# A recommendation network on one core: early stages in another order, dense products ahead of time, one feature buffer

### Which function is being tuned?

```python
def _mlp(x, Ws, bs):
    for W, b in zip(Ws, bs):
        x = jax.nn.relu(x @ W + b)
    return x
dense_out = _mlp(dense, [bw0, bw1, bw2], [bb0, bb1, bb2])           # dense (512, 13), widths 512, 256, 128
sparse_embeds = emb_tables[jnp.arange(26)[None, :], sparse]         # 26 tables of 12500 x 128, indices (512, 26)
features = jnp.concatenate([dense_out[:, None, :], sparse_embeds], axis=1)
inter = jnp.einsum('bnd,bmd->bnm', features, features)
interacted = inter[:, _TRIU[0], _TRIU[1]]                           # 351 pairs
concat = jnp.concatenate([dense_out, interacted], axis=-1)
out = _mlp(concat, [tw0, tw1, tw2, tw3, tw4], [tb0, tb1, tb2, tb3, tb4])   # widths 1024, 1024, 512, 256, 1
return out.squeeze(-1)
```

### Which lines change?

- A new stage ZD multiplies the dense block (t = 0 of layer 0) of tiles 1 to 3 ahead of time, in six groups of three matmuls that go through the four psT banks; ScalarE or VectorE copies each into `zD`. Layer 0 of those tiles then begins at t = 1, and its stage Z adds `zD`. Dhi and Dlo take space with the early tensors.
- FT has one buffer in place of two: the feature copies of a half tile wait for the gram of the half tile before. The ring of gathered rows has 19 places in place of 20.
- Only half tile 1 has its gram split in GL and GH; half tile 3 had it too.
- The list up to the first layer products is reordered. The bottom network's B1 and B2 are cut into parts set between weight pieces, with G2 and BD for their ScalarE parts; piece 11 moves ahead of tile 0's products. The list of every tile is changed in details.
- `wide` (biases and last weights, broadcast) is loaded after the low pairs of half tile 1, and no longer ahead of the last weight pieces.
- In the last tile the layer of 256 outputs begins with its bias as a matmul by a row of ones and is done in parts (MP).
- VIA_PSUM is 17, so all 17 weight pieces still take stage W; a stage R without PSUM is there and not used. The five DMAs of a half tile's low pairs are issued by the same engine as before.

```diff
-SPLIT = (1, 3)
-RING = 20
+SPLIT = (1,)
+RING = 19
 TBUFS = 4
-FTBUFS = 2
...
-    order = [("BT",), ("B0", 0), ("B0", 1), ("B0", 2), ("B0", 3), *cast(0, 1), ("B1", 0), *w(0), *cast(2, 3),
-             ("B1", 1), *w(1), *cast(4), ("F", 0, 0), ("B2",), *w(2), ("D0", 0), ("D0", 1), ("F", 0, 1), *cast(5), *w(3),
-             ("DS",), *w(4), ("F", 0, 2), *cast(6), ("F", 0, 3), *w(5), *gram("G", 0), *cast(7), ("EL", 0), ("EX", 0, 0),
-             ("EX", 0, 1), ("F", 1, 0), *cast(8), *w(6), ("F", 1, 1), ("X", 0), *w(7), *cast(9), *gram("GL", 1), ("EL", 1),
-             *cast(10), *w(8), ("M", 0, 0, 0, 0, 1), ("F", 1, 2), *w(9), ("F", 1, 3), ("M", 0, 0, 1, 0, 1),
-             *gram("GH", 1), ("EX", 1, 0), ("EX", 1, 1), ("X", 1), *cast(11), *w(10),
-             *cast(12, 13)]
+    def zd(k, n):
+        return [("ZD", k, n)]
+
+    order = [("BT",), ("B0", 0), ("B0", 1), ("B0", 2), ("B0", 3), ("B1", 0, 0, 2), *cast(0), *w(0), ("B1", 0, 2, 4),
+             *cast(1, 2), *w(1), ("G2", 0), ("B1", 1, 0, 2), *w(2), *cast(3), ("B1", 1, 2, 4), *w(3),
+             *cast(4), ("G2", 1), ("F", 0, 0), *w(4), ("B2", 0, 1), *cast(5), ("F", 0, 1), *w(5), ("B2", 1, 2), *cast(6), ("BD",),
+             ("D0", 0), *w(6), ("F", 0, 2), ("DS",), *cast(7), *w(7), ("F", 0, 3), *cast(8), *w(8), *gram("G", 0),
+             *cast(9, 10), ("EL", 0), ("F", 1, 0), ("EX", 0, 0), ("EX", 0, 1), *w(9), ("D0", 1), ("F", 1, 1),
+             *w(10), *cast(11), *gram("GL", 1), ("EL", 1), *w(11), *zd(1, 0), ("F", 1, 2), *zd(2, 0), ("F", 1, 3),
+             ("X", 0), *zd(1, 1), *gram("GH", 1), *cast(12), ("EX", 1, 0), ("EX", 1, 1), *zd(3, 0),
+             ("M", 0, 0, 0, 0, 1), ("M", 0, 0, 1, 0, 1), ("X", 1), *zd(2, 1), *zd(3, 1), *cast(13)]
...
-        order += m(0, 0, 1, 4) + z(0, 0) + before(("A", k - 1, 2, 0), ("L", k - 1, 2, 0)) + m(0, 1, 0 if k else 1, 3)
+        order += m(0, 0, 1, 4) + (f(0, 1) if k == 1 else []) + z(0, 0) + before(("A", k - 1, 2, 0), ("L", k - 1, 2, 0)) + m(0, 1, 1, 3)
         order += turn(0, 0) + m(0, 1, 3, 4) + lo(0, 0) + z(0, 1) + before(("M3", k - 1))
         if k == 0:
-            order += w(11) + f(0, 0) + m(1, 0, 0, 2) + turn(0, 1) + cast(14) + lo(0, 1) + f(0, 1) + m(1, 0, 2, 4) + d(0)
-            order += w(12) + m(1, 1, 0, 4) + cast(15) + f(0, 2) + w(13) + f(0, 3) + m(1, 0, 4, 6) + grams("G", 0)
-            order += m(1, 0, 6, 8) + z(1, 0) + w(14) + f(1, 0) + m(1, 1, 4, 5) + turn(1, 0) + e("EL", 0) + m(1, 1, 5, 8)
-            order += lo(1, 0) + e("EX", 0, 0) + z(1, 1) + e("EX", 0, 1) + cast(16) + d(1) + w(15) + f(1, 1) + m(2, 0, 0, 1)
-            order += turn(1, 1) + m(2, 0, 1, 4) + lo(1, 1) + e("X", 0) + grams("GL", 1) + e("EL", 1) + w(16) + f(1, 2)
-            order += f(1, 3) + m(2, 0, 4, 5) + grams("GH", 1) + m(2, 0, 5, 8) + e("EX", 1, 0) + e("EX", 1, 1) + e("X", 1)
-            order += z(2, 0) + [("M", k + 1, 0, 0, 0, 1)] + [("F", 4, 0), ("F", 4, 1)]
+            order += f(0, 0) + f(0, 1) + w(12) + m(1, 0, 0, 2) + turn(0, 1) + cast(14) + lo(0, 1) + f(0, 2) + d(0) + w(13)
+            order += m(1, 0, 2, 4) + cast(15) + f(0, 3) + w(14) + m(1, 1, 0, 1) + cast(16) + g("G", 0) + e("EL", 0)
+            order += m(1, 1, 1, 4) + e("EX", 0, 0) + e("EX", 0, 1) + d(1) + w(15) + f(1, 0) + m(1, 0, 4, 7) + w(16)
+            order += m(1, 0, 7, 8) + f(1, 1) + z(1, 0) + m(1, 1, 4, 6) + turn(1, 0) + lo(1, 0) + m(1, 1, 6, 8) + z(1, 1)
+            order += f(1, 2) + m(2, 0, 0, 1) + turn(1, 1) + f(1, 3) + m(2, 0, 1, 2) + lo(1, 1) + g("G", 1) + e("X", 0)
+            order += m(2, 0, 2, 8) + e("EL", 1) + e("EX", 1, 0) + e("EX", 1, 1) + z(2, 0) + [("F", 4, 0)]
+            order += e("X", 1)
         elif more:
             order += f(0, 2) + f(0, 3) + m(1, 0, 0, 2) + turn(0, 1) + lo(0, 1) + [("Y", k - 1)] + m(1, 0, 2, 4)
-            order += grams("G", 0) + e("EL", 0) + m(1, 1, 0, 4) + e("EX", 0, 0) + e("EX", 0, 1) + d(1) + f(1, 0) + f(1, 1)
-            order += m(1, 0, 4, 8) + z(1, 0) + f(1, 2) + f(1, 3) + m(1, 1, 4, 5) + turn(1, 0) + lo(1, 0) + e("X", 0)
-            order += m(1, 1, 5, 6) + grams("G", 1) + m(1, 1, 6, 8) + e("EL", 1) + z(1, 1) + m(2, 0, 0, 1) + e("EX", 1, 0)
-            order += turn(1, 1) + m(2, 0, 1, 4) + lo(1, 1) + e("EX", 1, 1)
-            if k + 2 < TILES:
-                order += [("F", 2 * k + 4, 0), ("F", 2 * k + 4, 1)]
-            order += m(2, 0, 4, 8) + e("X", 1) + z(2, 0) + [("M", k + 1, 0, 0, 0, 1)]
+            order += g("G", 0) + e("EL", 0) + m(1, 1, 0, 4) + e("EX", 0, 0) + e("EX", 0, 1) + d(1) + f(1, 0) + f(1, 1)
+            order += m(1, 0, 4, 8) + z(1, 0) + m(1, 1, 4, 6) + turn(1, 0) + e("X", 0) + lo(1, 0) + f(1, 2)
+            order += m(1, 1, 6, 7) + f(1, 3) + m(1, 1, 7, 8) + z(1, 1) + g("G", 1) + m(2, 0, 0, 1) + e("EL", 1) + turn(1, 1)
+            order += lo(1, 1) + m(2, 0, 1, 4) + e("EX", 1, 0) + e("EX", 1, 1) + m(2, 0, 4, 8)
+            order += ([("F", 2 * k + 4, 0), ("F", 2 * k + 4, 1)] if k + 2 < TILES else []) + e("X", 1) + z(2, 0)
         else:
-            order += m(1, 0, 0, 2) + turn(0, 1) + lo(0, 1) + [("Y", k - 1)] + m(1, 0, 2, 4) + m(1, 1, 0, 4)
-            order += m(1, 0, 4, 8) + z(1, 0) + m(1, 1, 4, 6) + turn(1, 0) + lo(1, 0) + m(1, 1, 6, 8) + z(1, 1)
-            order += m(2, 0, 0, 2) + turn(1, 1) + lo(1, 1) + m(2, 0, 2, 4) + m(2, 1, 0, 4) + m(2, 0, 4, 8) + z(2, 0)
-            order += m(2, 1, 4, 6) + turn(2, 0) + lo(2, 0) + m(2, 1, 6, 8) + z(2, 1) + turn(2, 1) + lo(2, 1)
-            order += [("M3", k), ("Y", k)]
+            order += m(1, 0, 0, 2) + turn(0, 1) + lo(0, 1) + [("Y", k - 1)] + m(1, 0, 2, 4) + m(1, 1, 0, 1)
+            order += m(1, 0, 4, 8) + z(1, 0) + m(1, 1, 1, 4) + turn(1, 0) + lo(1, 0) + m(1, 1, 4, 8) + z(1, 1)
+            order += m(2, 0, 0, 3) + turn(1, 1) + lo(1, 1) + m(2, 0, 3, 4) + m(2, 1, 0, 4) + m(2, 0, 4, 8) + z(2, 0) + m(2, 1, 4, 6) + turn(2, 0) + m(2, 1, 6, 8)
+            order += z(2, 1) + lo(2, 0) + [("M3", k)] + turn(2, 1) + [("MP", 0)] + [("MP", 1)] + lo(2, 1) + [("MP", 2), ("Y", k)]
...
+def first_kt(k, layer):
+
+    return 1 if layer == 0 and k > 0 else 0
...
-        FT = sb("FT", [P, FTBUFS, SUB, FEATURES], F32)
+        FT = sb("FT", [P, SUB, FEATURES], F32)
+        zD = sb("zD", [P, TILES - 1, 2, BANK], F32)
...
-            sp.dma_start(wide[:, :], wide_row.partition_broadcast(P)).then_inc(wide_loaded, 16)
-
-            sp.wait_ge(bottom_product, 8)
+                load_piece(sp, p)
+
+            sp.wait_ge(idx_step, 3)
             sp.wait_ge(bottom_out, 8)
-            sp.wait_ge(idx_step, 3)
             for p in range(EARLY_PIECES, PIECES):
-                load_piece(p)
+                load_piece(sp, p)
             sp.wait_ge(ones_made, 1)
             for s in range(SUBS):
                 move_low(s)
+                if s == 1:
+                    sp.dma_start(wide[:, :], wide_row.partition_broadcast(P)).then_inc(wide_loaded, 16)
...
-                if j >= 2 and t0 == 0:
+                if j >= 2 and t0 == first_kt(k, layer):
...
+            def last_products(ps, blocks, terms):
+
+                for t in blocks:
+                    for term in terms:
+                        a = (hhi if term[0] == "h" else hlo)[2]
+                        b = (whi if term[1] == "h" else wlo)[3]
+                        last = nc.tensor.matmul(ps[:, 0:M3_N], a[:, t, :], b[:, 0, M3_N * t:M3_N * (t + 1)],
+                                                start=(t == 0 and term == "hh" and blocks == range(4)),
+                                                stop=(t == 3 and term == "lh"))
+                return last
...
+                elif s[0] == "ZD":
+                    _, k, n = s
+                    pe.wait_ge(d_split, 1)
+                    pe.wait_ge(w_lo_made, 2)
+                    ps, full = t_bank(s)
+                    at = slice(BANK * n, BANK * n + BANK)
+                    hi, lo = Dhi[:, P * k:P * k + P], Dlo[:, P * k:P * k + P]
+                    for i, (a, b) in enumerate(((hi, whi[0]), (hi, wlo[0]), (lo, whi[0]))):
+                        last = nc.tensor.matmul(ps[:, :], a, b[:, 0, at], start=(i == 0), stop=(i == 2))
+                    last.then_inc(full, 1)
...
+                    if s[1] == TILES - 1:
+
+                        pe.wait_ge(wide_loaded, 16)
+                        pe.wait_ge(ones_made, 2)
+                        nc.tensor.matmul(ps[:, 0:M3_N], D[0:1, 0:P], wide[0:1, W_B3:W_B3 + M3_N],
+                                         start=True, stop=False)
+                    else:
+                        pe.wait_ge(h_split, L_JOB["L", s[1], 2, 0] + 1)
+                        last_products(ps, range(4), ("hh", "hl", "lh")).then_inc(full, 1)
+                elif s[0] == "MP":
+                    j = T_JOB["M3", TILES - 1]
+                    ps, full = psT[j % TBUFS], t_full[j % TBUFS]
+                    if s[1] == 0:
+                        pe.wait_ge(h_split, L_JOB["L", TILES - 1, 2, 0] + 1)
```

(102 more changed lines are left out.)

36 lines of the change are left out of this document (21 added, 15 removed).

### What did one profiled run look like?

The page is one execution under the profiler, slowest core; times in us unless marked ns, Lnnn a source line. Parts: engine busy times, 40 slices in busy tenths (PEclk is TensorE's granted clock), DMA queues, the critical chain, the costliest instruction groups (busy, mean ns, idle before and its releaser), DMA issues.

```text
span 189.9 us, 4880 instructions
## 1 busy us (share of the span) xinstructions
PE 166.5 (88%) x1982; PEld 127.9 (67%) x1982; DVE 89.4 (47%) x230; ACT 73.4 (39%) x167; POOL 100.1 (53%) x112
## 2 busy tenths in 40 slices
PE   1899964687389999996999999999999999999982
PEld 1445542354268878874888787788888788888881
DVE  4203788056435534972723735733382663331423
ACT  2647758450452612940622444612263531110210
POOL 4777777777777777777777777777100000000000
PEclk9999988576859999999999999999999999999999
DMA  4999999933222222332222232222100000000000
GB/s 95 320 368 393 387 386 363 311 76 62 49 59 55 54 55 47 60 64 63 49 50 58 59 59 54 57 55 57 29 6 4 5 10 0 0 0 0 3 0 0
DMA packets 9556, 18.15 MB, mean 96 GB/s; under 512 B 3864, under 2 KB 5144, under 8 KB 9407
## 3 DMA queue, kind: packets, MB, share of 16 engines
q1 hardware_dynamic: 5918, 11.00, 16.5%
q0 software_dynamic: 3328, 6.82, 16.3%
q10 hardware_dynamic: 288, 0.03, 0.1%
HBM read 17.60 MB, written 0.00 MB: 93 GB/s over the span
## 4 chain that ended last, share of the span: by engine, by line
PE 80%; DVE 8%; DMA 4%; issue 4%; SPq 2%; ACT 1%; DVEq 0%
PE psO L471 48%; PE psG L442 9%; PE psG L501 5%; PE psT L481 5%; PE psT L419 5%; DMA X<-low 3%; PE psT L517 3%; PE psT L534 3%; DVE wlo L617 3%; SPq L351 2%; DMA sp_idx<-in_sparse 1%; DVE X L575 1%; DVE z L665 1%; PE psO L508 1%; PE psG L495 1%
## 5 line engine op out<-in xcount | busy, mean ns | idle before, releaser
L392 POOL DMA_INDIRECT emb<-in_tables,rows x104 | 98.9, 951 | 33.1 <-issue 30.5
L471 PE MATMUL psO<-whi,hhi 128*128 128x512 f32 (+1 forms) x104 | 41.8, 402 | 0.1
L471 PE MATMUL psO<-whi,hlo 128*128 128x512 f32 (+1 forms) x104 | 39.0, 375 | 0.0
L471 PE MATMUL psO<-wlo,hhi 128*128 128x512 f32 (+1 forms) x104 | 39.0, 375 | 0.0
L725 ACT ACTIVATE hhi<-psT 128x512 fp32r<-128x512 f32 (+1 forms) x21 | 12.1, 578 | 49.2 <-PE psT L481 49.2
L617 DVE TENSOR_TENSOR wlo<-raw,psT 128x512 fp32r<-128x512 f32 x34 | 21.7, 681 | 15.3 <-PE psT L517 15.1
L671 DVE SCALAR_TENSOR_TENSOR hlo<-psT,hhi 128x512 fp32r<-128x512 f32 (+1 forms) x21 | 14.0, 666 | 24.8 <-ACT hhi L725 24.8
L546 ACT COPY FT<-psT 128x512 f32<-128x512 f32 x24 | 14.6, 626 | 24.2 <-PE psT L419 24.1
L442 PEld LDWEIGHTS psG<-FT 128*26 128x26 f32 (+1 forms) x1280 | 15.4, 108 | 10.4 <-issue 8.2
L442 PE MATMUL psG<-FT 128*26 128x26 f32 (+2 forms) x1280 | 18.7, 193 | 4.0 <-issue 1.7
L419 PE MATMUL psT<-ident,emb 128*128 128x128 f32 x104 | 17.2, 287 | 5.6 <-DMA emb<-in_tables,rows 5.3
(11 more groups left out here) (65 smaller groups left out, 163.5 us busy)
## 6 DMA issues: line engine op xcount, KB each, us to landing
raw<-in_tw SPq DMA_DIRECT2D x17, 512.0 KB, 12.7
emb<-in_tables,rows POOLq DMA_INDIRECT x104, 2.8
wide<-in_wide_row SPq DMA_DIRECT2D x1, 1024.0 KB
b<-in_bw SPq DMA_DIRECT2D x1, 512.0 KB, 3.7
b<-in_bw SPq DMA_DIRECT2D x1, 128.0 KB, 3.6
X<-low SPq DMA_DIRECT2D x8, 10.5 KB
X<-low SPq DMA_DIRECT2D x8, 8.2 KB
X<-low SPq DMA_DIRECT2D x8, 6.0 KB
```

The costliest lines, as they stand in the source:

```text
L392: nc.gpsimd.indirect_dma_start(out=emb[:, n % RING, :], out_offset=None, in_=tables, in_offset=bass.IndirectOffsetOnAxis(ap=rows[:, n:n + ...
L471: last = nc.tensor.matmul(ps, a, b, start=(t == 0 and i == 0), stop=(last_t and i == 2))
```

### What were the times without the change?

| what | value |
|---|---|
| median of 3 runs | 191.72 us (190.31 to 194.16) |
| the profiled execution: time, span | 191.79 us, 189.9 us |
| busy: PE, PEld, DVE | 166.5, 127.9, 89.4 us |
| busy: ACT, POOL | 73.4, 100.1 us |
| moved by DMA | 18.15 MB |

### What happened to the run time?

Run time went down by 4.0%.

The changed kernel takes 183.41 us (median of 4 runs, 182.41 to 184.51), the kernel before on the same chip 192.94 us (4 runs, 190.31 to 195.31): ratio 0.960, 95% interval 0.949 to 0.972. Some executions of a kernel take over 1.5% longer than its fastest one; the ratios leave these out, so 0.960 is not the ratio of the two medians. The profiled execution took 182.41 us with a span of 180.6 us, 9.3 us less than before.

What follows compares the result with a forecast made beforehand. TensorE was taken to bound the kernel only after the first 55 us or so, nearly gapless from there to 183 us. Sum: 191.7 - 4.1 - 3.0 - 1.0 = 183.6 us; forecast 183.5 us, range 180 to 188.

Steps and rivals of the forecast that it cites:

- The early stage I take as even: Before about 53 us: no gain; a sooner row block is set against six groups of products and one more weight piece.
- Dense products moved, 4.1 us: Behind 53 us: six groups of three matmuls, 0.69 us each, leave tiles 1 to 3 for early idle time; 4.1 us.
- One gram split fewer, 3.0 us: Half tile 3, 80 to 90 us: 128 fewer small matmuls, 1.9 us, plus about half of 2.19 us idle; 3.0 us.
- Tail, 1.0 us: Last tile: bias add (0.44 us) goes, some 0.6 us of final products moves ahead of the last split; 1.0 us.
- The way to slower, one feature buffer: Seven half tiles' feature copies wait for grams; 1.6 us each, 11 us back, about 195 us; slower by over 2%: 0.06.

### Why was the prediction right?

The forecast was 183.5 us (180 to 188); 183.41 us was measured, a ratio of 0.960 (0.949 to 0.972). The span fell by 9.3 us where the sum had 8.1. That this is near is in part luck: two of its terms, 7.1 us together, were largely given back, and a gain of nearly 5 us came from the early stage, to which it gave none.

**Main cause.** The largest single part shown is the early stage. The new early list and the later load of the 1 MB broadcast row, alone in the kernel before, brought it to 0.977 (0.966 to 0.988) of its time, 2.3 of the 4.0%. The first product over X starts at 48.78 in place of 52.92 us, and the first fifteen matmuls take 3.9 us in place of 5.85: TensorE comes to them from tile 0's own dense products, now behind the last gram part, and no longer from 2.3 us of idle time at half clock. The later stages' list, one feature buffer, one split gram and the new tail, without the early part, gave 0.990 (0.985 to 0.995). Run in one set, the first of these kernels took 187.00 to 187.44 us, the second 189.17 to 191.71. The two ratios multiply to 0.967; the changed kernel without the dense products done ahead measured 0.969 (0.959 to 0.979).

**"The early stage I take as even": missed.** The prediction named the load of the broadcast row as a reason for a sooner row block and then gave it no time, since the added products would eat it. In the changed kernel the products over X start 2.5 us sooner with the added products already done, and the first fifteen run at full clock, which saves 2.3 us more. Two things held this stage up before. VectorE works in list order and stood 6.58 us at the split of half tile 0, with weight subtractions and low copies behind it; and that split's DMAs landed at 40 us because the broadcast row was queued ahead of them. With only the split's place mended the start moved by 1.7 us; with the list alone by 1.9; with list and load by 4.1. In the changed kernel itself the load counts for little: with it put back ahead of the weights, the low copies waited 2.38 us for DMAs again, but the products over X started 0.26 us later and the time was 183.15 us, no longer than the changed kernel's. There TensorE has dense products to do meanwhile, and a gap inside the next gram shrank from 1.28 to 0.23 us.

The clock was in the rows, 0.80 from 40 to 50 us and 5.85 us for the fifteen matmuls, and was not priced. At full clock a matmul of 512 columns takes 0.23 us in the chain (nine in 2.07 us), at the lower of the two levels 0.43 (nine in 3.88 us). The Trainium skill ("TensorE: Matmul & The Clock Gate", section "Wait — 56ns, not 53.3ns?") gives 215.7 ns from start to start at 2.4 GHz and 426.7 ns at 1.2 GHz for such a matmul. At the lower level the trace agrees; at the upper one it shows 0.23 us, 6% more.

**Dense products moved, 4.1 us: right in size, wrong in effect.** The six groups did leave the long stretch. But the first of each pair used to run while TensorE waited for X. Without them the waits ahead of layer 0 are 4.4 us (2.2 with the products put back), nine matmuls behind the longest wait run at half clock (3.88 against 2.07 us), and in the early stage the products delay the start from 48.45 to 50.39 us. With them put back the ratio was 0.969 in place of 0.960, with overlapping intervals, the times 182.11 to 185.88 us against 182.41 to 184.51, and the profiled span the same (180.3 against 180.6 us): the move is not shown to gain anything by itself. What failed is the step that the stretch, nearly gapless before, would stay so when work is taken out of it: it was gapless in part because that work lay across a wait.

**One gram split fewer, 3.0 us: largely given back.** With the split put back into the changed kernel the time was 183.96 us, ratio 0.964 (0.954 to 0.973): about 0.5 us worse, within the noise, where 3.0 were expected. Both savings were there, 2.4 us less busy time in the stretch's grams and 2.0 us less idle time (0.5 in place of 2.5). But the split lets the low pairs' DMAs start sooner. Without it the row block of half tile 3 is late: five DMAs issued in turn take 4.05 us, TensorE stands 2.73 us, and half clock follows. With the split put back that wait was 1.06 us and the clock behind it full. In the kernel with the late part alone the waits for X grew by 2.8 us, and the long stretch had the length of before (129.68 against 129.74 us).

With two of the five DMAs issued by ScalarE the wait shrank to 1.63 us, the half clock behind it went and the stretch became 2.1 us shorter, though the time did not change (183.57 us) and ScalarE's casts, now behind its issues, made TensorE wait 1.6 us elsewhere. The Trainium skill ("DMA: Bandwidth & Descriptors", section "Issuing engines are not separate DMA queues") says that issuing from several engines at once saves only the sequencers' time to start the DMAs, which is usually small next to the DMA itself. In this trace it is not small: 0.70 to 0.87 us each, against 1.1 us from the end of the last issue to the split.

**Tail, 1.0 us: right.** From the first transposes of the last tile's layer 2 to the end it is 6.25 us in place of 7.24, and about 6.3 in the variants that keep the new tail.

**The way to slower, one feature buffer: did not happen.** The feature copies cost TensorE 0.3 us of waiting in the changed kernel.

The 9.3 us of the span thus come to: start 2.5, tail 1.0, stretch 5.8. In the stretch, dense products 4.1, the first fifteen matmuls' clock 2.3, one weight piece 0.5 and the grams' busy time 2.4 (12.3 to 9.9 us) leave; 2.1 us of idle time and 1.8 us of half clock come in. That is 5.4 of 5.8 us; the rest is not assigned.

### What carries over to other kernels?

Before you move work off a busy engine, ask what that work was covering. A stretch without gaps can owe this to the very products that you take out; price the wait behind them (here SyncE's 4 us of issuing), and the clock that the gap costs after it. And where an engine follows a fixed list, look for a wait at its head with ready work behind it, and for work of its own that could lie across the wait. Mending both, together with a large load that nobody needed yet in front of small urgent DMAs, was worth more here than the matmuls saved.

### What was not expected of the hardware?

A short gap can cost more than its length, through the clock. Ahead of tile 1, TensorE stood still and then ran nine matmuls of 512 columns. After gaps of 1.06, 1.63, 1.65 and 2.59 us (the gram split, two issuing engines, the dense products put back, the late part alone) the nine took 2.32 to 2.35 us. After 2.73 us in the changed kernel they took 3.88 us, and after 3.72 us (the load put back) 3.71, at half clock. The length of the gap is not all that counts: in the kernel before, the first fifteen matmuls over X came behind 2.30 us only and ran at 0.60, but there the clock was low already (0.80 from 40 to 50 us, with the engine busy 7.0 of 10 us).

Grams of 128 small matmuls stall in the middle with no releaser in the profile. In the gram ahead of the start, in the changed kernel and then with two issuing engines:

```profile
46.57 0.29 PE L460 MATMUL psG<-FT 128*26 128x12 f32 x16 [1.28 <-issue]
```

```profile
47.48 0.29 PE L459 MATMUL psG<-FT 128*26 128x12 f32 x16 [2.85 <-issue]
```

The stall stands at the same place of the program in both, behind the 112th of the 128, and in the kernel with the load put back as well (0.23 us). The DMA rows point to instructions that were not there yet. A packet on the instruction queue (q8, about 16 KB each: 15 packets, 0.25 MB in the changed kernel) starts between 44.2 and 44.4 us in the changed kernel and the matmuls go on at 46.57; with two issuing engines it starts between 45.0 and 45.2, and they go on at 47.48; with the load put back, between 44.4 and 44.6, and at 46.81. The kernel before has a stall in this gram too, with a packet between 47.2 and 47.4 and matmuls again at 49.72. That is 2.2 to 2.5 us each time. No run changed the loading of instructions, so the cause is argued from these times and not shown.
